# Extra matmuls on TensorE around the first counts of a graph-attention kernel

## The edit

A matmul on the constant ones_bf into numer[1], whose contents nothing has yet used, is put into TensorE's queue at two places: 2 of 512 columns behind top, and 24 of 64 columns between the count columns and the wall counts of group 0. Such matmuls compute nothing that is read. Nothing else changes.

```diff
+FILL = 2
+FILL_SMALL = 24
+SMALL = 64
...
+            def warm_small(n):
+                for _ in range(n):
+                    nc.tensor.matmul(numer[1][:, 0:SMALL], ones_bf[:, :], ones_bf[:, 0:SMALL], start=True, stop=True)
+
             def warm(n):
                 for _ in range(n):
                     nc.tensor.matmul(numer[1][:, :], ones_bf[:, :], ones_bf[:, :].unsqueeze(1).to_broadcast([P, N_I // P, P]),
...
+            warm(FILL)
             count_all(0)
+            warm_small(FILL_SMALL)
             count_levels(0)
             entities_at(-2)
             for n in range(2):
```

## What the kernel has to compute

```python
Wh = item_embs @ W                      # x, 4096 x 64
We = entity_embs @ W                    # 4096 x 64
scores = (Wh @ a1)[:, None] + (We @ a2)[None, :]
e = jnp.where(scores > 0, scores, ALPHA * scores)      # ALPHA = 0.2
e = jnp.where(adj > 0, e, NEG_BIG)                     # adj, 4096 x 4096, half of it 0
attention = jax.nn.softmax(e, axis=1)
h_prime = attention @ entity_embs + item_embs
y = x + jax.nn.elu(h_prime)
out = (y - m) / jnp.sqrt(v + 1e-5)      # m, v: mean and variance of each row of y
```

## The kernel as it stood

| | |
|---|---|
| time, median of 2 | 71.17 us (71.06 to 71.28) |
| the profiled execution's own time | 70.79 us |
| its span, slowest core (6) | 68.3 us |
| spans of cores 0 to 7 | 66.8, 67.5, 66.8, 66.8, 66.4, 67.9, 68.3, 66.4 us |
| mean granted TensorE clock of cores 0 to 7 | 0.959, 0.964, 0.961, 0.957, 0.977, 0.939, 0.942, 0.971 |
| busy on core 6: TensorE, VectorE, ScalarE, GpSimd | 56.4, 52.6, 44.5, 32.6 us |

### One profiled run, no edit

One profiled execution on the slowest core, in us unless ns is written; L12 is line 12 of the kernel. 1 busy time (PEld: TensorE's weight loads), 2 busy tenths in 40 slices (PEclk: granted clock), 3 DMA queues, 4 the chain that ended last, 5 costly groups with the idle time before them and its releaser, 6 DMA issues.

```text
span 68.3 us, 896 instructions; the slowest of 8 cores (66.4 to 68.3 us)
## 1 busy us (share of the span) xinstructions
PE 56.4 (83%) x218; PEld 21.1 (31%) x220; DVE 52.6 (77%) x125; ACT 44.5 (65%) x116; POOL 32.6 (48%) x39
## 2 busy tenths in 40 slices
PE   2869981989998799999999799998999999993000
PEld 1152210144242244334432253332224235561000
DVE  3044659773059999699899995799999999979860
ACT  3400516184383998999997788828959999915220
POOL 5009960000000003999996992069999991122200
PEclk9999999755579999999999999999999999999996
DMA  0699999999999999999912000000000000000001
GB/s 0 142 175 139 253 196 149 158 156 137 163 144 170 146 182 177 158 180 154 165 41 77 0 0 0 0 0 0 0 5 0 0 0 0 0 0 0 14 24 43
DMA packets 2469, 5.72 MB, mean 84 GB/s; under 512 B 352, under 2 KB 1120, under 8 KB 2464
## 3 DMA queue, kind: packets, MB, share of 16 engines
q0 software_dynamic: 1152, 4.19, 39.1%
q1 hardware_dynamic: 1168, 1.34, 9.0%
q10 hardware_dynamic: 144, 0.13, 0.7%
HBM read 9.73 MB, written 0.13 MB: 144 GB/s over the span
## 4 chain that ended last, share of the span: by engine, by line
PE 35%; DVE 23%; issue 12%; DMA 10%; POOL 7%; ACT 5%; SPq 2%; POOLq 0%; DVEq 0%; ACTq 0%
PE numer L798 16%; DMA ent<-ent_rows 10%; POOL m_wall L311 7%; PE numer L819 6%; DVE m_wall L399 5%; DVE z L490 4%; PE absent L753 4%; ACT prob L651 3%; PE turned L702 2%; PE s1p L843 2%; DVE ent_wa L342 2%; DVE s L348 2%; DVE wall L356 1%; SPq L281 1%; DVE m_row L375 1%
## 5 line engine op out<-in xcount | busy, mean ns | idle before, releaser
L311 POOL TENSOR_TENSOR m_wall<-m_row,wall 128x512 bf16<-128x512 bf16 x20 | 25.1, 1291 | 21.2 <-DVE m_row L375 17.0
L798 PE MATMUL numer<-prob,ent 128*65 128x512 f32 x52 | 24.9, 600 | 0.6 <-ACT prob L651 0.5
L651 ACT ACTIVATE prob<-z,s_bias 128x512 f32<-128x512 f32 x26 | 18.0, 718 | 3.7 <-DVE z L490 3.7
L490 DVE SCALAR_TENSOR_TENSOR z<-s1p,s_kink,m_wall 128x512 f32<-128x512 f32 x26 | 18.5, 741 | 1.1 <-POOL m_wall L311 1.0
L579 ACT ACTIVATE thermo<-steps_row,s_next 128x128 bf16<-128x128 bf16 x30 | 9.9, 390 | 2.0 <-DVE s_next L436 2.0
L798 PEld LDWEIGHTS numer<-prob,ent 128*65 128x65 f32 x52 | 6.2, 137 | 11.0 <-ACT prob L651 6.4
L753 PE MATMUL absent<-wall,thermo 128*128 128x512 bf16 x30 | 8.5, 412 | 0.2
L702 PE MATMUL turned<-ent,ones 128*128 128x512 f32 x8 | 6.9, 988 | 0.8 <-DMA ent<-ent_rows 0.8
L356 DVE TENSOR_SCALAR wall<-adj 128x2048 bf16<-128x2048 bf16 x8 | 5.8, 730 | 1.5 <-DMA adj<-adj_t 1.5
L342 DVE TENSOR_TENSOR ent_wa<-ent,aux 128x256 f32<-128x256 f32 (+3 forms) x5 | 2.9, 577 | 4.6 <-PE aux L709 2.6
L301 POOL DMA_DIRECT2D adj<-adj_t x8 | 4.4, 595 | 3.6 <-DMA ent<-ent_rows 3.6
(11 more groups left out here) (110 smaller groups left out, 59.8 us busy)
## 6 DMA issues: line engine op xcount, KB each, us to landing
adj<-adj_t POOLq DMA_DIRECT2D x8, 512.0 KB, 17.5
ent<-ent_rows SPq DMA_DIRECT2D x1, 325.0 KB, 6.7
ent<-ent_rows SPq DMA_DIRECT2D x1, 260.0 KB, 4.8
ent<-ent_rows SPq DMA_DIRECT2D x1, 195.0 KB, 7.0
ent<-ent_rows ACTq DMA_DIRECT2D x1, 130.0 KB, 2.6
ent<-ent_rows SPq DMA_DIRECT2D x1, 130.0 KB, 3.6
xt<-x_t SPq DMA_DIRECT2D x1, 128.0 KB, 7.1
xr<-x_rows SPq DMA_DIRECT2D x1, 128.0 KB, 2.1
```

What stands on the lines that cost most here:

```text
L311: nc.gpsimd.tensor_tensor(m_wall[:, t % YR, :], m_row[:, g % 2, :], tile_of(wall, t), ALU.add).then_inc(m_wall_by_pool, 1)
L490: nc.vector.scalar_tensor_tensor(out=z[:, t % ZR, :], in0=s1p[:, :], scalar=s2_kink[:, t:t + 1], in1=m_wall[:, t % YR, :], op0=ALU.max, op ...
L651: nc.scalar.activation(prob[:, t, :], z[:, t % ZR, :], ACT.Exp, bias=s2_bias[:, t:t + 1]).then_inc(prob_made, 1)
L798: mm = nc.tensor.matmul(numer[g % 2][0:FE, :], ent[:, t, :], prob[:, t, :], start=t == START[g], stop=t == START[g + 1] - 1, skip_group_ch ...
```

## Forecast, written ahead of the run

The prediction took a chain through VectorE, TensorE's counts and s1p as the bound, not a busy engine. Fillers 1.7 us late, then full-clock pace, summed to -0.65 us on the slowest core: 70.5 us forecast, range 69.7 to 71.9 us.

## On the chip

Run time went down by 2.2%.

The kernel with the change took 69.62 us (median of 11, 68.69 to 70.57) against 71.06 us before (median of 10, 70.49 to 71.37). The ratio is 0.978, with a 95% interval of 0.972 to 0.984: faster, by 1.4 us.

A forecast was written before the change was run, and what follows sets the result against it.

The forecast's parts named there:

- Where the stage is bound: First counts: bound by a chain, not a busy engine; VectorE makes level steps and first wall, TensorE counts, s1p ends it.
- The columns' price: 1024 columns behind top and 1536 before the wall counts: 0.94 and 1.42 us at half clock, 0.52 and 0.78 at full.
- the rival: Clock not back sooner, or each small filler pays its own weight load: 72.9 us; slower by over 2% had chance 0.11.
- What the fillers do for a core that fell ahead of them: On core 6, unbroken TensorE work from 12.0 us brings the clock back near 15.7 us, not 19.3; s1p ends 19.6, not 20.25.
- What they do for a core that fell later: In the first counts the low-clock spell goes, against up to 0.5 us of delay.
- The sum: On the slowest core the stage's s1p ends at 19.6 instead of 20.25 us: -0.65 us.
- The strongest way to the other side: Clock not back sooner, or weight load per small filler: 1.7 us or more bare on the slowest core, 72.9 us; slower-by-over-2% chance 0.11.

## Review

### Why the prediction was half right, and wrong in its sum

The 1.4 us have two causes. The larger, or at least half of them, is a step outside the cores' spans, which comes when TensorE's queue is a few matmuls longer. The time of an execution less its slowest core's span, the remainder, fell from 2.49 to 2.82 us in the kernel before (by chip) to 1.81 us, so by 0.7 to 1.0 us. The other is TensorE's clock in the first counts, which shortens the slowest core's span by what is left, 0.4 to 0.7 us. The number for the clock: with the change and four more 512-column fillers ahead of the spread of the scores' end no core fell to half clock, and the slowest span was 1.2 us shorter than before (67.65 against 68.85 us); with all fillers moved behind the wall counts it was 1.55 us longer. The number for the step: with 24 matmuls only at the very end of TensorE's queue, where they fill nothing and nobody waits for them, the remainder was 1.78 us against 2.70 us.

- **Where the stage is bound.** The prediction took it for a chain through TensorE's first counts that sets the whole span. It holds: in the profiles of all kernels a core's span is the start of s1p, the product that ends this stage, plus 49.2 to 50.6 us.
- **The columns' price.** It put 0.94 and 1.42 us on the wide and small fillers at half clock, 0.52 and 0.78 us at full. Measured from start to start they took 0.83 and 1.25 us, and 0.58 and 0.70 us. That each small filler would pay a weight load of its own, a part of the rival, did not come: the trace has 24 loads, 0.77 us in all, but they run beside the matmuls, and 24 fillers in 0.70 us are 29 ns each, and 52 ns each at half clock. The Trainium skill, "TensorE: Matmul & The Clock Gate", section "Wait — 56ns, not 53.3ns?", puts the distance of back-to-back matmuls at columns divided by 1.2 GHz when cold and columns divided by 2.4 GHz plus about 2.5 ns when warm. An estimate by that rule for 64 columns is 53.3 ns cold and 29.2 ns warm, and the trace, with 52 and 29 ns, agrees.
- **What the fillers do for a core that fell ahead of them.** It said that the stretch at half clock would end near 15.7 us and not at 19.3, for -0.65 us. It read both ends of the old stretch a little early: on core 6 of before the clock fell near 12.7 us and was back near 19.5. On core 3 after the change it fell near 12.6 us and was back at 16.0, and on cores 3 and 4 the stage, from top (the product ahead of the wide fillers) to s1p, took 6.19 us, against 6.77 us on core 6 of before: -0.58 us.
- **What they do for a core that fell later.** It said that the stretch at half clock would go, for up to 0.5 us of delay. It went on most: five cores kept full clock against two, at 5.14 to 5.38 us for the stage against 6.31 to 6.52 us on the cores that had fallen later before. The delay of a stage at full clock was about 0.2 us (5.14 against 4.96 us), and 0.4 us against the 4.74 us of such cores with the wide fillers alone. It stayed on core 0, where the clock fell among the fillers and 1.0 us of them lay bare.
- **The sum.** This is the step that failed: "Sum: -0.65 us on the slowest core", taken for the whole of the time. The time of an execution is the slowest span and a remainder, and the prediction put the change of the remainder at nothing, without a reason. It was 2.49 us in the profiled execution of before and is 1.76 to 1.87 us in all twelve of after. For the span the size was right, from 68.3 us in the one execution of before to a median of 67.7, but with some luck: in the profiled execution after, the slowest core was not one of those that the sum was made for but the one whose clock fell among the fillers, and its span was 68.3 us again. With -0.65 us in the span and -0.7 us outside, the forecast would have been 69.7 us against the measured 69.62; 70.5 us, with 69.7 as the lowest bound, was too high. A gain of over 2% had been given a chance of 0.12; the ratio, 0.978 (0.972 to 0.984), leaves open on which side of 2% it lies.
- **The strongest way to the other side**, 72.9 us, asked for a clock that does not come back sooner, with 1.7 us of filler bare. Something like it was measured only with the fillers moved behind the wall counts, where the slowest span grew by 1.55 us: ratio 1.010.

What the step outside the span is, is shown only by what goes with it. Queue 8 is one of the DMA queues that carry instruction fetches. Every kernel with one fetch of it inside the span has a median remainder of 2.5 to 2.8 us (0, 0 and 2 added matmuls), and every kernel with two has 1.76 to 1.84 us (5 to 30 added, wherever they stand). On all eight cores of a profile the second one comes the earlier, the more matmuls stand ahead in TensorE's queue: at 49 to 52 us with the change, at 54 to 57 us with 5 more matmuls, at 59 to 65 us with 24 at the very end. The Trainium skill, "Runtime: NRT & Kernel Launch", section "Instruction fetch mechanics", says that an engine's instructions come in blocks of 16 KiB which its sequencer fetches ahead by itself; the second fetch in the profile after, about 17 KB at 52 us, agrees in size. That in the kernel before this block is fetched only after the last instruction, so that the end of the program waits for it, fits all nine kernels and the moments of the fetch, but no trace reaches past the last instruction, and it stays an inference. Where exactly between 2 and 5 matmuls the step lies was not tried.

### What to carry to other kernels

Before pricing a change in a profile, take the slowest span from the same execution's time and look at the remainder: if it moves, the number of an engine's instructions may have a price or a gain of its own, and a change of a few instructions should be tried once where it can do nothing else. Filler matmuls pay when they stand in TensorE's idle time ahead of a chain that it then sets, and they must stand ahead of the fall: the same 26, put behind the wall counts, made the slowest span 1.55 us longer and the kernel 1% slower. With eight cores it is the latest core that counts, so all gaps ahead of the stage are to be filled: with one gap filled three or four cores still fell, with two three, with all three none, in one profile each.

### What the runs showed of the hardware

- The remainder outside the spans takes one of two levels that do not overlap: 1.74 to 1.87 us in all 33 executions of the six kernels with two fetches, and 1.90 to 3.06 us, with medians of 2.5 to 2.8 us, in all 55 of the three kernels with one.
- Idle stretches of 0.5 to 0.7 us in TensorE can go ahead of a fall from 2.4 to 1.2 GHz, but the idle time of a core does not tell whether it falls. Before the change core 3, idle for 0.61, 0.51 and 0.66 us in this stage, fell near 13.3 us; core 4, idle for 1.38, 0.50 and 0.60 us at the same places, kept full clock. What decides it is open.
- The clock's records can be missing. In the kernel with a wait in place of the fillers, core 4 shows a granted clock of 1.00 throughout this stage and a mean of 0.990, yet its top took 2.07 us and its wall counts 1.89 us, the half pace of other cores. There the durations are to be trusted over the row.
